# Deferring one matrix product in a linear-attention kernel, and making the next layer's first norm early

**Trace summary.** The page is one execution under the profiler, slowest core; times in us unless marked ns, Lnnn a source line. Parts: engine busy times, 40 slices in busy tenths (PEclk is TensorE's granted clock), DMA queues, the critical chain, the costliest instruction groups (busy, mean ns, idle before and its releaser), DMA issues.

```text
span 2260.0 us, 60686 instructions
## 1 busy us (share of the span) xinstructions
PE 2066.4 (91%) x23176; PEld 1320.7 (58%) x23176; DVE 1841.9 (81%) x2894; ACT 1538.5 (68%) x2881; POOL 1026.2 (45%) x1376
## 2 busy tenths in 40 slices
PE   2489799999999999999999999999988789999997
PEld 2234366566665666656666565665555467777776
DVE  6788788888888888898988989888866567777774
ACT  3489677777777777777777777777756535666654
POOL 1005765372835538273563827446290113334434
PEclk9999999999999999999999999999999989999999
DMA  8536423243232433323243342333322120111100
GB/s 285 191 119 203 149 77 101 81 102 98 74 99 75 107 82 95 101 71 103 81 100 85 89 104 75 96 88 84 91 67 60 31 61 12 35 53 36 37 21 20
DMA packets 360813, 199.91 MB, mean 88 GB/s; under 512 B 304336, under 2 KB 313296, under 8 KB 358608
## 3 DMA queue, kind: packets, MB, share of 16 engines
q1 hardware_dynamic: 360528, 196.04, 30.8%
HBM read 123.87 MB, written 72.09 MB: 87 GB/s over the span
## 4 chain that ended last, share of the span: by engine, by line
PE 71%; ACT 11%; issue 6%; DVE 4%; POOL 4%; DMA 2%; SPq 1%; ACTq 0%; POOLq 0%; DVEq 0%
PE PS L1297 22%; PE PS L1311 15%; PE PS L1375 6%; PE PS L1390 5%; ACT XN L790 4%; PE PS L1348 3%; ACT Y L767 3%; PE PS L1476 3%; PE PS L1509 3%; PE PS L1547 3%; PE PS L1495 2%; PE PS L1332 2%; PE PS L1537 2%; PE PS L1339 2%; DMA XP<-in_x 1%
## 5 line engine op out<-in xcount | busy, mean ns | idle before, releaser
L1036 DVE SCALAR_TENSOR_TENSOR Y<-PS,CW,Y 128x504 f32<-128x504 f32 (+2 forms) x1536 | 1114.1, 732 | 233.9 <-ACT Y L760 200.0
L1297 PE MATMUL PS<-XT,WH 128*128 128x512 f16 x2048 | 617.3, 383 | 6.3 <-DVE Y L1036 6.3
L760 ACT ACTIVATE Y<-PS,CW 128x512 f32<-128x512 f32 x512 | 394.4, 773 | 324.2 <-PE PS L1297 320.3
L1297 PE MATMUL PS<-XT,WL 128*128 128x512 f16 x1024 | 390.7, 382 | 0.0
L1311 PE MATMUL PS<-WOS,XN 128*128 128x256 f16 x3072 | 380.0, 274 | 2.7 <-DVE XN L1051 1.7
L1311 PEld LDWEIGHTS PS<-WOS,XN 128*128 128x128 f16 x3072 | 301.9, 98 | 95.0 <-issue 3.1
L586 POOL TENSOR_SCALAR KD<-SCR 128x32 f32<-128x32 f32 x16 | 5.8, 362 | 660.9 <-DMA SCR<-PGD 660.9
L611 POOL TENSOR_TENSOR SCR<-SCR 128x31 f32<-128x31 f32 (+15 forms) x496 | 284.9, 574 | 38.9
L1297 PEld LDWEIGHTS PS<-XT,WH 128*128 128x128 f16 x2048 | 168.9, 98 | 209.0 <-issue 42.2
L608 POOL TENSOR_TENSOR SCR<-SCR 128x31 f32<-128x31 f32 (+15 forms) x496 | 271.4, 547 | 38.9
L790 ACT ACTIVATE XN<-PS,KN 128x256 f32<-128x256 f32 x512 | 212.7, 466 | 16.4 <-PE PS L1311 16.4
(11 more groups left out here) (140 smaller groups left out, 2976.7 us busy)
## 6 DMA issues: line engine op xcount, KB each, us to landing
PGD<-SCR SPq DMA_DIRECT2D x128, 256.0 KB, 2.1
SCR<-PGD SPq DMA_DIRECT2D x128, 256.0 KB, 3.2
EQD<-XN SPq DMA_DIRECT2D x32, 512.0 KB, 2.6
SCR<-EQD SPq DMA_DIRECT2D x128, 128.0 KB, 2.6
SCR<-QND SPq DMA_DIRECT2D x128, 128.0 KB, 3.1
SCR<-in_wall SPq DMA_DIRECT2D x8, 1024.0 KB, 7.2
SCR<-PGD SPq DMA_DIRECT2D x64, 128.0 KB, 3.2
ED<-SCR SPq DMA_DIRECT2D x16, 512.0 KB, 2.7
```

What stands on the lines that cost most here:

```text
L760: A_.activation(Y[:, b, :], PJ[b][:, :], ACT.Identity, scale=CW[:, h[1] % NH, cw0 + 3:cw0 + 4], bias=CW[:, h[1] % NH, cw0 + 4:cw0 + 5]).th ...
L1036: V_.scalar_tensor_tensor(yv[:, :, m:T], pv[:, :, 0:T - m], CW[:, h[1] % NH, cw0 + 3 - m:cw0 + 4 - m], yv[:, :, m:T], ALU.mult, ALU.add).t ...
L1297: ins = mm(PJ[b][:, :], wt[:, c, w0:w0 + P], XT[:, g % 3, xi, :], start=(n == 0), stop=(n == 5))
```

**Timings so far.**

| what | value |
|---|---|
| time, median of 3 | 2255.5 us |
| profiled execution, its own time | 2261.75 us |
| its span | 2260.0 us |
| TensorE busy | 2066.4 us (91%) |
| VectorE busy | 1841.9 us (81%) |
| ScalarE busy | 1538.5 us (68%) |
| GpSimd busy | 1026.2 us (45%) |
| chain that ended last: TensorE, ScalarE, VectorE | 71%, 11%, 4% |
| TensorE busy in 1700 to 1750, granted clock | 42.24 us, 1.00 |
| TensorE busy in 1800 to 1850, granted clock | 41.10 us, 0.88 |

**Task.**

```python
x = x + delta(layernorm(x))        # 16 heads, key size 128, value size 256
x = x + cross(layernorm(x), ctx)   # 32 query heads of 8, 8 key/value heads
x = x + ffn(layernorm(x))          # 256 -> 1024 -> 256, gelu

# delta, per sequence and head (q, k, v: projection, 4-tap causal convolution, silu; q, k l2-normed)
state = state * at
err = vt - einsum('bhkv,bhk->bhv', state, kt)
state = state + bt * einsum('bhk,bhv->bhkv', kt, err)
ot = einsum('bhkv,bhk->bhv', state, qt)
...
out = outs.reshape(b, t, HV * DV) @ Wo
```

**Modification.** Five things. In the values-alone steps TensorE's `outputs` of a head moves from the end of its step to the next step, behind that step's first projection. The first attention group's statistics, norm, transposes and query copies move into the values-alone steps of heads 11 to 14 of the last group, into other tiles and banks (`XN0`, `PJ[2:4]`), and its rows and values are loaded there (`early`); the 130 and 6 idle products are removed. GpSimd's memsets for attention are reordered around it. The inverses and the query norms are stored and loaded separately, with a semaphore each (`st_le`, `st_qn`), the inverses once they are made. TensorE's wait for the last residual moves behind the first two score products.

Functions that only moved to another place in the file (`keys`, `attended`, `rows`, `result`, `moments`) are left out, but for the waits that they gained.

```diff
@@ -175,6 +175,7 @@
         VTS = [XTF[:, 512 * n:512 * n + 512].rearrange("p (b c) -> p b c", c=CD) for n in range(2)]
         QT = [KQ[:, n] for n in range(2)]
         RS = U0S[:, 0, 0:32]
+        XN0 = [KQ[:, 1].rearrange("p k t -> p (k t)").rearrange("p (a e) -> p a e", e=E)] + [XN[:, 0]] * (G - 1)
         OB = M[:, 0].rearrange("p a t -> p (a t)").rearrange("p (n d) -> p n d", d=D8)
 
...
@@ -351,7 +352,7 @@
                         sp.nop(nofuse=True)
                 sp.dma_start(XT[:, g % 3], XHD[g]).then_inc(S[f"ld_xt{g % 3}"], 16)
 
-            def load_pair(w):
+            def load_inverses(w):
 
                 g, off = w
                 b = ds(g * 2 + off // 8, 1)
@@ -363,6 +364,13 @@
                 for q in range(4):
                     sp.dma_start(EN[u][32 * q:32 * q + 32, :, (q % 2) * 32:(q % 2) * 32 + 32],
                                  ED[b, 32 * q + l0:32 * q + l0 + 8, :].rearrange("o l (j i) -> (o j) l i", j=BL)).then_inc(S[f"ld_en{u}"], 16)
+
+            def load_norms(w):
+
+                g, off = w
+                b = ds(g * 2 + off // 8, 1)
+                u = (off // 2) % 2
+                l0 = 4 * (off % 8)
                 if after(w, 4):
                     sp.wait_ge(S["m_done"], heads(back(w, 2)))
...
@@ -399,7 +407,7 @@
                 b = ds(g * 2 + off // 8, 1)
                 for s in range(2):
                     sp.wait_ge(S[f"st_pg{s}"], batches(k, 64, 64))
-                sp.wait_ge(S["st_le"], batches(k, 32))
+                sp.wait_ge(S["st_le"], batches(k, 16))
                 sp.nop(nofuse=True)
                 kb = PGD[b].rearrange("o p h (a y) -> (o p) (h a) y", y=P)
...
@@ -421,13 +429,19 @@
                 src = BED.rearrange("p (b i) -> b p i", i=BL)[ds(g * 2 + off // 8, 1)]
                 sp.dma_start(BLN[:, :], src.rearrange("o p i -> (o p) i")).then_inc(S["ld_bl"], 16)
 
-            def store_lanes(k):
+            def store_inverses(k):
+                g, off = k
+                b = ds(g * 2 + off // 8, 1)
+                sp.wait_ge(S["lane"], batches(k, LANE_OPS, LANE_OPS - 2))
+                sp.nop(nofuse=True)
+                sp.dma_start(ED[b].rearrange("o p x -> (o p) x"), scr(1024, 1024)).then_inc(S["st_le"], 16)
+
+            def store_norms(k):
                 g, off = k
                 b = ds(g * 2 + off // 8, 1)
                 sp.wait_ge(S["lane"], batches(k, LANE_OPS, LANE_OPS))
                 sp.nop(nofuse=True)
-                sp.dma_start(ED[b].rearrange("o p x -> (o p) x"), scr(1024, 1024)).then_inc(S["st_le"], 16)
-                sp.dma_start(QND[b].rearrange("o p x -> (o p) x"), QNL[:, :]).then_inc(S["st_le"], 16)
+                sp.dma_start(QND[b].rearrange("o p x -> (o p) x"), QNL[:, :]).then_inc(S["st_qn"], 16)
 
             def residual(g):
...
+                n = v[0] * NH + v[1] - (G - 1) * NH
+                if n == 4:
+                    attended(0)
+                if n == 6:
+                    sp.wait_ge(S["vw_mm"], at(2 * ((G - 1) * NH + 4)))
+                    rows(0)
+                if n == 10:
+                    sp.wait_ge(S["vw_mm"], at(2 * ((G - 1) * NH + 8)))
+                    rows(1)
+
             sp.wait_ge(S["zero_e"], at(2))
             stored_eq(NP)
             load_eq((0, 0))
@@ -459,7 +520,9 @@
 
                 ph = k[1] % 8
                 if v is not None and ph == 0 and exists(back(k, 16)):
-                    sp.wait_ge(S["st_le"], batches(back(k, 16), 32, 32))
+                    sp.wait_ge(S["st_le"], batches(back(k, 16), 16, 16))
+                    sp.nop(nofuse=True)
+                    sp.wait_ge(S["st_qn"], batches(back(k, 16), 16, 16))
                     sp.nop(nofuse=True)
                 if ph == 1 and exists(back(k, 8)) and not (v is None and k[1] > NH):
                     load_lanes(back(k, 8))
@@ -469,15 +532,20 @@
                     sp.wait_ge(S["tern_done"], 7)
                     sp.dma_start(WRAW[1], w2).then_inc(S["ld_tern2"], 16)
                 if v is None and k[1] == NH + AHEAD - 1:
-                    store_lanes((0, 0))
-                    sp.wait_ge(S["st_le"], at(32))
-                    load_pair((0, 0))
                     load_gram((0, 0))
+                    store_inverses((0, 0))
+                    sp.wait_ge(S["st_le"], at(16))
+                    load_inverses((0, 0))
+                    store_norms((0, 0))
                     load_lanes((0, 8))
+                    sp.wait_ge(S["st_qn"], at(16))
+                    load_norms((0, 0))
                 if exists(v):
+                    early(v)
                     v1, v2 = (v[0], v[1] + 1), (v[0], v[1] + 2)
                     if exists(v2) and v2[1] % 2 == 0:
-                        load_pair(v2)
+                        load_inverses(v2)
+                        load_norms(v2)
                     if exists(v1):
                         load_gram(v1)
                     if v[1] % NH == 1 and after(v, NH):
@@ -499,7 +567,8 @@
                 if exists(back(k)):
                     spill_q(back(k))
                 if v is not None and ph == 7 and exists(back(k, 15)):
-                    store_lanes(back(k, 15))
+                    store_inverses(back(k, 15))
+                    store_norms(back(k, 15))
                 if ph == 0 and exists(back(k, 8)):
                     load_beta(back(k, 8))
                 if ph == 2 and exists(back(k, 8)):
...
@@ -617,6 +650,8 @@
                 pool.nop(nofuse=True)
                 nc.gpsimd.tensor_scalar(QL[:, :], QL[:, :], 1e-24, None, ALU.max).then_inc(S["lane"], 1)
                 pool.wait_ge(S["lane"], batches(k, LANE_OPS, LANE_OPS - 1))
+                if after(k, 8):
+                    pool.wait_ge(S["st_qn"], batches(k, 16))
                 nc.gpsimd.tensor_tensor(QNL[:, :], QL[:, :], MHALF[:, :], ALU.pow).then_inc(S["lane"], 1)
 
             def step(v, k):
@@ -634,25 +669,21 @@
 
             for s in range(2):
                 pool.wait_ge(S[f"st_pg{s}"], at(16 * (NHEADS // 2)))
-            pool.wait_ge(S["st_le"], at(32 * 2 * G))
+            pool.wait_ge(S["st_le"], at(16 * 2 * G))
             nc.gpsimd.memset(scr(0, 4096), 0.0).then_inc(S["kg_zero"], 1)
-            for b in range(4):
-                pool.wait_ge(S[f"proj{b}"], at(NHEADS))
-            pool.wait_ge(S["kg_zero"], at(1))
-            nc.gpsimd.memset(WLF[:, 0:4096], 0.0).then_inc(S["kg_zero"], 1)
-            pool.wait_ge(S["kg_zero"], at(2))
-            pool.wait_ge(S["nu_mm"], at(NHEADS))
-            pool.wait_ge(S["m_done"], at(NHEADS))
-            for n in range(2):
+            def zero_values(n):
                 v = VBS[n]
-                if n == 0:
-                    nc.gpsimd.memset(SQ[:, :], 0.0).then_inc(S["idle_zero"], 1)
                 nc.gpsimd.memset(v[:, :, :, :], 0.0).then_inc(S["zeroed"], 1)
                 pool.wait_ge(S["zeroed"], 3 + 3 * n)
                 nc.gpsimd.memset(v[0:64, :, 0, 8:9], 1.0).then_inc(S["zeroed"], 1)
                 pool.wait_ge(S["zeroed"], 4 + 3 * n)
                 nc.gpsimd.memset(v[64:128, :, 1, 8:9], 1.0).then_inc(S["zeroed"], 1)
                 pool.wait_ge(S["zeroed"], 5 + 3 * n)
+
+            pool.wait_ge(S["qs_mm"], at(NHEADS))
+            nc.gpsimd.memset(SQ[:, :], 0.0).then_inc(S["idle_zero"], 1)
+            pool.wait_ge(S["st_be"], at(16))
+            zero_values(0)
 
             def value_blocks(i):
                 pool.wait_ge(S[f"ld_vt{i % 2}"], at(32 * (i // 2) + 32))
@@ -687,8 +718,16 @@
                     pool.wait_ge(S["hh_done"], at(4 * n + f + 1))
                     nc.gpsimd.tensor_tensor(HL[hf][:, f, :], H[hf][:, f, :], HH[hf][:, f, :], ALU.subtract).then_inc(S["hl_done"], 1)
 
+            value_blocks(0)
             rstd_rows(0)
-            value_blocks(0)
+            for b in range(4):
+                pool.wait_ge(S[f"proj{b}"], at(NHEADS))
+            pool.wait_ge(S["kg_zero"], at(1))
+            nc.gpsimd.memset(WLF[:, 0:4096], 0.0).then_inc(S["kg_zero"], 1)
+            pool.wait_ge(S["kg_zero"], at(2))
+            pool.wait_ge(S["nu_mm"], at(NHEADS))
+            pool.wait_ge(S["m_done"], at(NHEADS))
+            zero_values(1)
             for i in range(G + 1):
                 live, last, following = i < G, i > 0, i + 1 < G
...
@@ -849,15 +895,11 @@
                     silu_v(v, 1)
                 if exists(k):
                     tap(k, 3)
+                if exists(v) and v[0] * NH + v[1] == (G - 1) * NH + 14:
+                    act.wait_ge(S["gr_mm"], at(NHEADS))
+                    queries(0)
 
             schedule(act, step)
-
-            def queries(i):
-                for c in range(2):
...
@@ -888,7 +930,6 @@
                         ins = A_.activation(H[hf][:, f, cols], TRB[f % 2][:, cols], ACT.Gelu, bias=B1[:, 2 * f + e:2 * f + e + 1])
                     ins.then_inc(S["gelu_done"], 1)
 
-            queries(0)
             for i in range(G + 1):
```

(127 more changed lines are left out.)

8 lines of the change are left out of this document (1 added, 7 removed).

**Estimate beforehand.** The prediction took TensorE, busy 91% of the span, to bound the kernel. Its terms, 6.5 + 17.5 + 5 - 1 = 28 us, less 3 us for the clock, left about 25 us: 2230 us, range 2222 to 2240.

**After the run.** Faster: a run takes 1.6% less time than it did.

The changed kernel takes 2221.89 us (median of 4 runs, 2219.21 to 2228.18) against 2256.36 us before (4 runs, 2255.46 to 2257.71): a ratio of 0.9843, 95% interval 0.9825 to 0.9862. Run again beside 9 runs of the kernel before (2258.51 us) it took 2224.98 us, ratio 0.9853 (0.9838 to 0.9869). The saving is 34 us in the median; about 25 were forecast. The first median lies 0.1 us under the lower end of the forecast's range.

The account below looks back on a forecast made before the run.

Parts of the forecast that it names:

- The term for the clock: Start of attention: without the 130 idle products it may begin at the lower clock level; 3 us taken off the saving.
- the early norm: Turn to attention: only the residual add, about 1.5 us, remains between last mix and softmax; 17.5 us gone, the largest term.
- The deferred mix: Values-alone steps: the next projection fills TensorE's 1.55 us idle gap; about 0.4 us a step, 6.5 us over 17.
- The inverses stored ahead of the query norms: First values step: TensorE's inverse starts at about 262 instead of 266.95, saving 5 us.
- The cost of the norm's work in the values-alone steps: First group's statistics, norm, transposes and query copies fit into slack of VectorE, TensorE and ScalarE; about 1 us of cost.
- The strongest way to end slower: Lower clock level over attention's first 35 us of products would add 30 us, about 2261 us; chance of slower 0.02.

**Why the prediction fell short.**

The forecast was 2230 us, from three gains of 6.5, 17.5 and 5 us, less 1 us for moved work and 3 us for a lower clock. The changed kernel took 2221.9 us, and 2223.3 us over all its 8 runs. The three gains were right in mechanism and nearly in size. The term for the clock had the wrong sign, and that put the time below the range. "At equal clock" below means by a fit over all runs, which gives 1.8 us for each 0.001 of mean granted clock.

- The main cause of the measured outcome is the early norm, forecast at 17.5 us between the last mix and the first softmax. In the traces the stretch from the start of the last mix to the first softmax maximum shrank from 20.1 to 2.4 us, by 17.7 us; with this part alone the kernel took 2240.76 us, 17.6 us less than before.
- The deferred mix: that the next projection fills TensorE's wait of 1.55 us and that VectorE's low half of the values then binds was forecast at 0.4 us a step, 6.5 us over 17 steps. A step of 9.62 us became one of 9.16 us, so 0.46 us a step. With the deferral alone the kernel took 2250.91 us, 7.5 us less than before.
- The inverses stored ahead of the query norms: forecast at 5 us. The profile shows 5.9 us by the first inverse product, of which 1.3 us had arisen earlier; this part alone gave 5.3 us in the median, 3.6 us at equal clock.
- The cost of the norm's work in the values-alone steps: forecast at 1 us. It fits the slack: TensorE's 1.09 us of transposes fell into its wait, and the parts leave no such loss to see.
- The step that failed is "without the 130 idle products attention may begin at the lower level: I take off 3 us". Attention does spend time at the lower level, but so it did before: the mean clock of its first 94 us was 0.85 before, and 0.80 and 0.85 in two profiles after. With the 130 idle products put back ahead of attention the kernel took 2237.59 us, 14.3 us more than without, at nearly the same mean clock (0.9912 for 0.9905). No clock that they held shows, so there was none to take off. The clock falls in attention's first group itself: with 48 idle products inside that group the same 94 us had 0.95. The forecast had one low stretch after a wait to go by (12 products in 2.74 us for 1.47), and no row on what idle products ahead of a stage do for the stage.
- The clock came out in favour of the change: its mean is 0.9905 over 8 runs, that of before 0.9880 over 65, worth 4.5 us. Two sources can be named from the profiles. With the inverses stored apart the low clock around the first values step lasted 6.8 us for 10.2 us (in 11 of 12 profiles, and in none of five without), worth 1.7 us. And TensorE's wait in the values-alone steps: three low stretches, 5.0 us, in the profile before, none after. When that wait was half filled with idle products in the kernel before, the stretches were gone, but the time fell by only 2.7 us, with an interval that includes no change, and the deferral alone raised the mean clock by no more than 0.0008, 1.4 us. How the 4.5 us divide stays open.

So 29 us of shorter waits were forecast, less 1 us and 3 us; 30.7 us came, plus 4.5 us of clock. The strongest way to end slower, the lower level over 35 us of attention's products, did not come from the change: of attention's first 94 us the kernel before already spent about 28 us at the lower level (0.85 over 94 us), and the changed kernel 28 and 38 us in its two profiles.

**What to carry to other kernels.**

Idle products ahead of a stage are on the path once nothing else is waited for there, so price them at their full length and test them by putting them back: here 130 of them cost 14.3 us and held no clock that shows, though in the kernel before they had stood in a wait and cost little. What did hold the clock in the changed kernel was 48 idle products inside the stage whose own waits let it fall (2216.01 us for 2223.3 us); in two other orders of the kernel the same 48 gained nothing clear. A wait that is taken out of a step uncovers the next one. When TensorE's inverse products were moved ahead in these steps, it was a DMA queue that waited in order for a store nobody needed yet (7.3 us for TensorE, and 10 us of low clock), and the time stayed at 2224.2 us. With that store also moved behind the load it took 2210.3 us, 13 us less than the change. Where runs of a kernel differ by their granted clock, compare kernels at equal mean clock as well as by medians, or a 3 us term cannot be seen.

**What was not expected of the hardware.**

- Runs of the same kernel spread over 18 us (2249.8 us at a mean granted clock of 0.992 to 2268.3 us at 0.984) with nothing changed. At 1.8 us for each 0.001 of clock, 14 us of that go with the clock.
- With waits of 1.55 us in steps of 9.62 us the clock fell now and then (two or three times in three of four profiles between 1640 and 1797 us); with waits of 0.77 us in steps of 9.16 us it fell in none of seven between 1640 and 1777 us.
- GpSimd's power on 128x32 elements took 5.45 us in the trace before, nearly three times its product over 128x1024 elements (1.91 us). The store of the inverses waited for that one instruction (256.72 us, right behind its end at 256.64), which is why storing them ahead of it pays.
